# Routing slots placed by TensorE and rows scaled by ScalarE in the shared-expert stage

## The edit

TensorE now forms whole slot numbers in PSUM: a strictly triangular matrix times the one-hot rows, plus ones times the counts of earlier tiles, plus ones times a base for each expert. The counts come from two narrower bf16 scans on each partition. VectorE picks each token's own value a quarter at a time, and GpSimd reads the indices from `slot_i` directly. ScalarE multiplies the token rows by their scores, four instructions a batch, at fixed places of its program. VectorE multiplies the shared result by its gate before the routing steps of a group and adds it to the residual behind them. The expert numbers of the slot tiles are worked out in four parts, with the casts behind the last group. The first rows are loaded ahead of the first weights.

```diff
+    by_expert = [sb(f"by_expert{n}", [P, X * m], BF16) for n, m in enumerate((T7, TB))]
+    upto = [sb(f"upto{n}", [P, 1 + X * m], BF16) for n, m in enumerate((T7, TB))]
+    count, carry, first_base, last_base = (sb(n, [P, X], BF16) for n in ("count", "carry", "first_base", "last_base"))
...
+            load(0)
             sp.dma_start(gu_all(sw_raw, 0), gu_all(sw_d, 0)).then_inc(gu_in[0], 16)
-            load(0)
...
-                    wait(pe, "summed_out", 2)
-                    wait(pe, "rank_out", 2)
-                if k == 3:
-                    wait(pe, "summed_out", NQ)
-                    wait(pe, "rank_out", NQ)
+                    wait(pe, "count_out", 1)
+                if k in (3, 4):
+                    wait(pe, "picked", 2 * k - 4)
...
-            def rank_and_count(q):
+            def count_tokens():
                 wait(pe, "made", 4)
+                wait(pe, "counts_ready", 1)
                 wait(pe, "chosen", PB)
-                wait(pe, "summed_out", q)
-                wait(pe, "rank_out", q)
+                pe.matmul(pT[:, 1, 0:X], ones[:, :], count[:, :], start=True, stop=True).then_inc(s["counted"], 1)
+
+            def place(q):
+                wait(pe, "bases_ready", 1)
+                out = pT[:, q % 2, :].rearrange("p (t x) -> p t x", x=X)
+                parts = [(0, q * QT, min(T7, (q + 1) * QT), first_base)]
                 if q == NQ - 1:
-                    wait(pe, "marked", PB + 1)
-                rhs = onehot[:, quarter(q), :].rearrange("p t x -> p (t x)")
-                pe.matmul(pT[:, 0, :], ones[:, :], rhs, start=True, stop=True)
-                pe.matmul(pT[:, 1, :], before[:, :], rhs, start=True, stop=True).then_inc(s["counted"], 1)
+                    parts.append((1, T7, NT, last_base))
+                pe.matmul(out, before[:, :], onehot[:, quarter(q), :], start=True, stop=False)
+                for n, lo, hi, base in parts:
+                    at = slice(lo - q * QT, hi - q * QT)
+                    own_tiles = slice(lo, hi) if n == 0 else slice(lo - T7, hi - T7)
+                    pe.matmul(out[:, at, :], ones[:, :], before_tile(n, own_tiles.start, own_tiles.stop), start=False, stop=False)
+                    mm = pe.matmul(out[:, at, :], ones[:, :], base[:, :].rearrange("p (o x) -> p o x", o=1).broadcast_to([P, hi - lo, X]),
+                                   start=False, stop=(n, lo, hi, base) == parts[-1])
+                mm.then_inc(s["placed"], 1)
...
+                if (k, after) == (0, "gu0"):
+                    h2_transpose(0)
+                if (k, after) == (0, "gu1"):
+                    logits(0)
+                    h2_transpose(1)
+                if (k, after) == (0, "gu2"):
+                    logits(1)
+                if (k, after) == (1, "gu0"):
+                    h2_transpose(2)
+                if (k, after) == (1, "dn3"):
+                    logits(2)
+                    h2_transpose(3)
+                if (k, after) == (1, "gu1"):
+                    logits(3)
+                if (k, after) == (1, "dn1"):
+                    count_tokens()
+                if (k, after) in ((2, "dn3"), (3, "gu0")):
+                    place(2 * k - 4)
+                    place(2 * k - 3)
...
+            def split_by_expert(n):
+                lo, hi = ((0, T7), (T7, NT))[n]
+                wait(act, "marked", (1, PB + 1)[n])
+                act.activation(by_expert[n][:, :].rearrange("p (x t) -> p t x", x=X), onehot[:, lo:hi, :], ACT.Copy).then_inc(s["split_out"], 1)
...
+            def scale():
+
+                i = scaled[0]
+                scaled[0] += 1
+                n = i % R
+                wait(act, "scored", 1)
+                act.wait_ge(to_scale_in[n], (i // R + 1) * 16)
+                for t in range(G):
+                    x = to_scale[n][:, t, :]
+                    act.activation(x, x, ACT.Copy, scale=score[:, i * G + t:i * G + t + 1]).then_inc(s["row_scaled"], 1)
+
+            scale_at = [(2, 0), (2, 1), (2, 2), (3, 0), (3, 2), (4, 3), (4, 0), (4, 2), (5, 3), (5, 0), (5, 2),
+                        (6, 3), (6, 0), (6, 2), (7, 3), (7, 1)]
...
-                wait(pool, "row_scaled", 2 * k + 2)
+                wait(pool, "slots_out", k * G // QT + 1)
+                wait(pool, "row_scaled", G * (k + 1))
                 for t in range(G):
-                    pool.indirect_dma_start(out=xs_d, out_offset=bass.IndirectOffsetOnAxis(ap=where[k % R][:, t:t + 1], axis=0),
+                    pool.indirect_dma_start(out=xs_d, out_offset=bass.IndirectOffsetOnAxis(ap=slot_i[:, k * G + t:k * G + t + 1], axis=0),
                                             in_=to_scale[k % R][:, t, :], in_offset=None).then_inc(scattered[k % R], 16)
...
-            def add(k):
+            def chunk(k, j):
+                product(k, j)
+                product_rest(k, j)
+
+            def gate_result(k):
                 if k == 0:
                     wait(dve, "gb_in", 16)
                 wait(dve, "down_done", chunks(k, 3))
+                wait(dve, "y_added", k)
                 dve.tensor_tensor(gated[:, :, :], pY[:, :, :], gb[:, k // 2:k // 2 + 1, :].broadcast_to([P, G, E]), ALU.mult).then_inc(s["y_out"], 1)
+
+            def add_result(k):
...
-            def sum_copy(q):
-                wait(dve, "counted", q + 1)
-                dve.tensor_copy(tile_sum[:, :, quarter(q)], pT[:, 0, :].rearrange("p (t x) -> p x t", x=X)).then_inc(s["summed_out"], 1)
-
-            def scan_counts():
-                wait(dve, "summed_out", NQ)
-                flat = tile_sum[:, :, :].rearrange("p x t -> p (x t)")
-                link(dve.tensor_tensor_scan(upto[:, :, :].rearrange("p x t -> p (x t)"), flat, flat, 0.0, ALU.add, ALU.max))
-
-            def expert_starts():
-
-                total = upto[:, :, NT - 1]
-                link(dve.tensor_copy(count[:, 0:1], upto[:, 0, NT - 1:NT]))
-                link(dve.tensor_tensor(count[:, 1:X], total[:, 1:X], total[:, 0:X - 1], ALU.subtract))
...
+            def scan(n):
+                wait(dve, "split_out", n + 1)
+                dve.tensor_tensor_scan(upto[n][:, 1:], by_expert[n][:, :], by_expert[n][:, :], 0.0, ALU.add, ALU.max).then_inc(s["upto_done"], 1)
+
+            def counts():
+
+                wait(dve, "upto_done", 2)
+                link(dve.tensor_tensor(carry[:, :], at_end(0), at_start(1), ALU.subtract))
+                link(dve.tensor_tensor(count[:, :], carry[:, :], at_start(0), ALU.subtract))
+                dve.tensor_tensor(count[:, :], count[:, :], at_end(1), ALU.add).then_inc(s["counts_ready"], 1)
+
+            def tiles_of_experts():
+
+                wait(dve, "counted", 1)
+                dve.tensor_scalar(tiles_i[:, :], pT[:, 1, 0:X], float(P - 1), None, ALU.add).then_inc(s["count_out"], 1)
+                wait(dve, "count_out", 1)
                 link(dve.tensor_scalar(tiles_i[:, :], tiles_i[:, :], P.bit_length() - 1, None, ALU.logical_shift_right))
                 link(dve.tensor_scalar(tiles_f[:, :], tiles_i[:, :], 1.0, None, ALU.max))
+
+            def expert_starts():
+
                 link(dve.tensor_tensor_scan(tiles_upto[:, :], tiles_f[:, :], tiles_f[:, :], 0.0, ALU.add, ALU.max))
                 link(dve.tensor_tensor(start_f[:, :], tiles_upto[:, :], tiles_f[:, :], ALU.subtract))
...
+                link(dve.tensor_tensor(first_base[:, :], start_f[:, :], at_start(0), ALU.subtract))
+                dve.tensor_tensor(last_base[:, :], first_base[:, :], carry[:, :], ALU.add).then_inc(s["bases_ready"], 1)
+
+            def pick(q):
+
+                wait(dve, "placed", q + 1)
+                dve.tensor_tensor(own[:, :, :], pT[:, q % 2, :].rearrange("p (t x) -> p t x", x=X), onehot[:, quarter(q), :], ALU.mult).then_inc(s["picked"], 1)
+                wait(dve, "picked", q + 1)
+                link(dve.tensor_reduce(slot_f[:, quarter(q)], own[:, :, :], AX.X, ALU.add))
+                dve.tensor_copy(slot_i[:, quarter(q)], slot_f[:, quarter(q)]).then_inc(s["slots_out"], 1)
...
-                M = SLOT_TILES // 2
+                M = SLOT_TILES // 4
...
+            def tile_slots():
+
+                link(dve.tensor_copy(start_i[:, :], start_f[:, :]))
+                link(dve.tensor_scalar(expert_i[:, :], expert_f[:, :], 1.0, None, ALU.subtract))
+                link(dve.tensor_scalar(third_i[:, :], expert_i[:, :], float(THIRD_MUL), None, ALU.mult))
+                link(dve.tensor_scalar(third_i[:, :], third_i[:, :], THIRD_SHIFT, None, ALU.logical_shift_right))
+                link(dve.scalar_tensor_tensor(third_i[:, :], third_i[:, :], -float(SLOTS), expert_i[:, :], ALU.mult, ALU.add))
...
+            scan(0)
             chunk(0, 0)
-            chunk(0, 1)
+            product(0, 1)
             choose(0)
+            product_rest(0, 1)
+            mark_chosen(0)
+            choose(1)
             chunk(0, 2)
-            choose(1)
+            mark_chosen(1)
             for k in range(1, NG + 1):
```

(140 more changed lines are left out.)

35 lines of the change are left out of this document (4 added, 31 removed).

## The program it belongs to

```python
h = _layernorm(x) * (1 + ca) + sa
x = x + ga * _L0_attn_ref(h, W_qkv, W_out)
h = _layernorm(x) * (1 + cb) + sb
...
shared_out = _swiglu(x, shared_gate_w, shared_up_w, shared_down_w)
logits = x @ gate_w
topk_ids = jnp.argmax(logits, axis=-1)
scores = jax.nn.sigmoid(jnp.max(logits, axis=-1))[:, None]
xs = x * scores
tokens_per_expert = jnp.zeros((E,), jnp.int32).at[topk_ids].add(1)
order = jnp.argsort(topk_ids)
g = _grouped_mm(xs[order], routed_gate_w, tokens_per_expert)
u = _grouped_mm(xs[order], routed_up_w, tokens_per_expert)
routed_out = _grouped_mm(jax.nn.silu(g) * u, routed_down_w, tokens_per_expert)[jnp.argsort(order)]
...
x = x + gb * (shared_out + routed_out)
```

## Where the time went without the edit

| what | value |
| --- | --- |
| device time, median of 3 runs | 1501.42 us (1498.04 to 1505.55) |
| the profiled execution's own time | 1501.54 us |
| its span in the profile | 1499.9 us |
| busy: TensorE, VectorE, ScalarE, GpSimd | 88%, 49%, 46%, 48% |
| last matmul of attention, first matmul of `shared_first` | 641.52, 651.26 us |
| h_lo of groups 3 and 4 | 729.97, 756.27 us |
| slots cast to integers (slot_i) | 743.65 us |
| ScalarE on a 128x256 tile: copy, scale and shift from per-row operands | 384 ns, 588 ns |
| VectorE scaling a batch, 128x1024 | 1225 ns each |
| TensorE's waits for the logits, for the first tile sums | 2.29, 1.73 and 0.98 us |

### One profiled run, no edit

The page is one execution under the profiler, slowest core; times in us unless marked ns, Lnnn a source line. Parts: engine busy times, 40 slices in busy tenths (PEclk is TensorE's granted clock), DMA queues, the critical chain, the costliest instruction groups (busy, mean ns, idle before and its releaser), DMA issues. The chain is left out here.

```text
span 1499.9 us, 31629 instructions
## 1 busy us (share of the span) xinstructions
PE 1326.4 (88%) x10034; PEld 1122.0 (75%) x10037; DVE 739.8 (49%) x1529; ACT 691.1 (46%) x1228; POOL 719.3 (48%) x570
## 2 busy tenths in 40 slices
PE   4787889999999999959797779999999999969997
PEld 2676777888878787857676658888888878858886
DVE  3666766666676667554856522222222222206666
ACT  2565757777777677733222223333333333313332
POOL 1222534453535353550076766566574765224664
PEclk8898999999999999978898879999999999989998
DMA  6700020202021120052054454535453544233443
GB/s 210 234 2 2 22 71 16 78 21 70 21 70 50 40 71 20 28 141 63 15 179 140 130 197 169 172 137 182 167 182 126 182 169 140 98 99 95 144 141 112
DMA packets 97054, 157.68 MB, mean 105 GB/s; under 512 B 7512, under 2 KB 75096, under 8 KB 96864
## 3 DMA queue, kind: packets, MB, share of 16 engines
q1 hardware_dynamic: 61584, 98.91, 19.8%
q0 software_dynamic: 11008, 33.57, 7.0%
q10 hardware_dynamic: 24400, 24.39, 5.1%
HBM read 103.85 MB, written 52.99 MB: 105 GB/s over the span
## 5 line engine op out<-in xcount | busy, mean ns | idle before, releaser
L1791 POOL TENSOR_TENSOR w_hi<-raw,nought 128x1024 fp32r<-128x1024 f32 x62 | 117.4, 1893 | 153.9 <-DMA raw<-in_rw 143.3
L1931 DVE TENSOR_TENSOR r_prod<-r_U,r_act_g 128x512 f32<-128x512 f32 x84 | 58.1, 692 | 234.4 <-ACT r_act_g L1889 234.4
L708 POOL TENSOR_SCALAR_AFFINE_SELECT A<-A 128x1536 f32<-128x1536 f32 x64 | 100.7, 1574 | 143.4 <-ACT A L642 143.3
L1846 PE MATMUL r_D<-w_down,LG 128*128 x672 | 159.1, 380 | 1.5 <-ACT LG L1903 1.5
L1793 POOL TENSOR_TENSOR w_lo<-raw,w_hi 128x1024 fp32r<-128x1024 f32 x62 | 147.5, 2378 | 4.9
L1889 ACT ACTIVATE r_act_g<-r_G 128x512 f32<-128x512 f32 x84 | 50.2, 597 | 216.1 <-PE r_U L91 216.1
L1846 PEld LDWEIGHTS r_D<-w_down,LG 128*128 128x128 f32 x672 | 121.1, 190 | 15.1 <-issue 2.2
L1217 POOL DMA_INDIRECT slot_rows<-f_sw_raw,f_where x64 | 70.9, 1108 | 93.3 <-DVE f_where L1355 73.5
L688 POOL TENSOR_TENSOR qz<-qT,k_sums 128x512 f32<-128x512 f32 x33 | 42.1, 1275 | 133.1 <-DVE k_sums L769 133.1
L1925 DVE TENSOR_TENSOR x_lo<-r_X,x_hi 128x256 fp32r<-128x256 f32 x84 | 35.6, 424 | 123.0 <-ACT x_hi L1880 122.9
L642 ACT ACTIVATE A<-pS 128x1536 f32<-128x1536 f32 x64 | 92.2, 1441 | 0.0
(11 more groups left out here) (272 smaller groups left out, 3948.2 us busy)
## 6 DMA issues: line engine op xcount, KB each, us to landing
raw<-in_rw SPq DMA_DIRECT2D x64, 512.0 KB, 5.4
w_down<-in_rw SPq DMA_DIRECT2D x32, 512.0 KB, 3.8
slot_rows<-X SPq DMA_DIRECT2D x24, 512.0 KB, 6.2
r_rows<-slot_rows ACTq DMA_DIRECT2D x44, 256.0 KB, 2.9
slot_results<-LG ACTq DMA_DIRECT2D x42, 256.0 KB, 3.0
X<-in_x SPq DMA_DIRECT2D x8, 1024.0 KB, 12.1
f_sw_raw<-h_rows POOLq DMA_DIRECT2D x16, 512.0 KB, 4.5
out<-s_res SPq DMA_DIRECT2D x16, 512.0 KB, 3.1
```

The source lines that it names most:

```text
L708: pool.affine_select(out=a, in_=a, compare_op=ALU.is_ge, fill=0.0, base=0, pattern=[[0, 12], [1, P]], channel_multiplier=-1).then_inc(s["s ...
L1791: pool.tensor_tensor(w_hi[:, slot, w], raw[k][:, w], nought[:, :].broadcast_to([P, W3]), ALU.add).then_inc(w_lead, 1)
L1846: mm = pe.matmul(pD[:, 0:E], aT[k % 2][:, j, :], w_down[:, bass.ds(slot, 1), j * E:(j + 1) * E].rearrange("p a w -> p (a w)"), start=j == ...
```

## Timing with the edit

Run time went down by 1.7%.

The changed kernel takes 1474.56 us (median, 1473.71 to 1477.95) against 1499.88 us before. The ratio is 0.9829 with a 95% interval of 0.98 to 0.9858: 25 us or 1.7% faster. The span in the profile went from 1499.9 to 1473.4 us, and the stages behind `shared_first` moved forward as a whole: GpSimd enters the routed stage at 840.83 us instead of 867.25, 26.4 us earlier. That is the whole gain.

What follows compares the result with a forecast made beforehand. GpSimd's scatters were taken to pace the shared-expert stage's second half. Groups (22 to 27 us), opening (4 to 8) and last group (3 to 5), less small costs, were summed to 30 to 36 us: 1,468 us, range 1,459 to 1,482.

Steps and rivals of the forecast that it cites:

- the likeliest case: Whole kernel: 1,468 us, from a sum of 30 to 36 us off; faster by over 0.5% was given chance 0.94.
- the opening: Start of the shared-expert stage: rows loaded first, waits on logits and tile sums gone, 4 to 8 us more.
- the groups: Shared-expert stage: groups of four chunks fall from 25.5 to 20 to 21 us; five give back 22 to 27 us.
- the last group: End of the shared-expert stage: the final group of chunks gives 3 to 5 us more.
- The earlier start of the scatters: GpSimd in the shared-expert stage: first scatter near 718 instead of 749.86, 32 us earlier, last start near 822.
- GpSimd's chain set the end on both sides: Shared-expert stage, second half: GpSimd's 16 batches set the pace, last scatter at 857.71 before and near 822 after.
- The pace of the batches: GpSimd's scatters in the shared-expert stage: 6.5 us a batch after the change, against 6.7 us before.
- ScalarE's in-order waits: Scaling on ScalarE in the shared-expert stage: three beats are 19.5 us; with the waits, 20 to 21 us a group.
- The waits on the tile sums: Start of the shared-expert stage: these waits go, as part of a gain of 4 to 8 us.
- the gap of 5.8 us: GpSimd's batches in the shared-expert stage: the gap the tile table made near 808 goes; no separate size given.
- the small costs: Shared-expert stage: about 3 us of placing matmuls and 1.2 us of casts behind the final group are added.
- its sign of being wrong: Shared-expert stage: ScalarE's scaling between silu and next chunk waits for each load; group 27 us, kernel about 1,510 us.

## Review

### Why the prediction was right in its time and wrong in several of its steps

**The time.** The forecast was 1,468 us with a range of 1,459 to 1,482; measured were 1474.56 us, 25 us off instead of the 33 of the likeliest case. The forecast's own terms add up to 25 to 36 us, not to the 30 to 36 that it gave. That the time fell into the range is partly luck: the opening and the groups gave less than forecast, and the last group gave 7 to 9 us more.

**The main cause.** Before, VectorE ran three things in one in-order program: the chunks of the shared expert, the scaling of each batch that GpSimd scatters, which waits until the batch's rows are loaded, and wide routing steps. Each waited behind the others. In group 5 the table of slot-tile experts took the place of a scaling, and GpSimd stood idle 5.80 us. In group 7 the last scaling waited for its load until 851.32 us, and the rest of chunk 2, the table (4.6 us) and the last chunk all stood behind it:

```profile
813.28 0.98 POOL L1217 DMA_INDIRECT slot_rows<-f_sw_raw,f_where  x1 [5.80 <-DVE f_where L1355]
```

```profile
851.32 1.23 DVE L1354 TENSOR_TENSOR f_sw_raw<-f_sw_raw,score 128x1024 f32<-128x1024 f32 x1 [2.71 <-DMA f_sw_raw<-h_rows]
...
854.82 1.75 DVE L1336 TENSOR_TENSOR f_tile_sum<-f_iota_f,f_start_f 128x1536 f32<-128x1536 f32 x1
```

The change separates them, and that gave about half of the gain or more without the earlier start. With the first scatter at 748.7 us (before: 749.9) and with gating and table as before, but with the scalings on ScalarE, the kernel took 1485.8 us, against 1501.8 of the kernel before beside it. That is 16 us of the 27 that the whole change gives against the same runs; in the entry into the routed stage it is 13.1 of 26.4. These 13.1 us are 1.2 of start, 6.2 over fifteen batches (96.9 instead of 103.0) and 5.7 behind them (8.6 instead of 14.4). The trace shows how: while ScalarE waits for the last load, VectorE is already at the table.

```profile
840.13 1.75 DVE L1403 TENSOR_TENSOR f_after<-f_iota_f,f_start_f 128x1536 f32<-128x1536 f32 x1
```

```profile
842.37 1.70 ACT L1166 ACTIVATE f_sw_raw<-f_sw_raw,score 128x256 f32<-128x256 f32 x4 [2.88 <-DMA f_sw_raw<-h_rows]
```

Which part of the separation does it, the other engine or the other places of the scalings, is not shown: a run of the kernel before with nothing but the scalings moved was not made. The other engine is not needed: with the scaling back on VectorE, at the places of the change and with all else changed, the kernel took 1474.3 us, no loss at all. With the table alone in four parts the kernel before took 1495.7 us, 6.4 us less.

TensorE's waits fit this. Before, it waited 20.6 us for the gated result; four of the five waits, 13.8 us, are for a gating that stands in VectorE's program right behind a scaling, three times with a wait for the load ahead of it. In the run just told, with the scaling on ScalarE and the gating where it was, 1.5 us are left, and with the scaling back on VectorE and the gating ahead of it none. That these waits are not a price by themselves shows with the table alone in four parts: they were 23.0 us there, and the kernel was faster all the same.

**The earlier start of the scatters** was the prediction's main reason. Its moment was right, 718 us forecast and 721.1 measured, 28.8 us earlier than before. Its worth was not: it was taken over nearly whole into the end. With the scatters alone held back to 744.5 us, and their scalings with them, the kernel took 1482.9 us, so 23 us of start bought 8.3 us. The step that failed is the one that let GpSimd's chain set the end on both sides: started late it still runs at its own pace (fifteen batches in 95.2 us, with 3.0 us of waits for ScalarE). Started early it does not: GpSimd waits 15.2 us for ScalarE, whose scalings stand in the groups, and groups 4 to 6 take 18.6 to 19.7 us each.

**The pace of the batches** was given as 6.5 us. It was 107.1 us for fifteen, 7.1 us each, with those 15.2 us of waits, and the last scatter started at 833.0 us where 822 was forecast. The mechanism was in the prediction, among the costs of ScalarE's in-order waits, and a group was priced at 20 to 21 us with it. Groups 4 to 6 were better than that (18.6 to 19.7), group 2 far worse (31.2): its third scaling waits 9.70 us for a load that GpSimd issues only behind the first scatter, and group 3's rounded rows stand behind it. With that scaling moved behind those rows and behind silu and copy of the chunk that follows, the kernel took 1468.8 us. So this placement cost 5.8 us; the kernel missed the likeliest time by 6.6. The five groups from 2 to 6, from one remainder of the rows (h_lo) to the next, gave back 16.5 us (127.5 to 111.1), not 22 to 27.

**The opening** was to give 4 to 8 us and gave none: group 2 starts at 703.86 us, before at 703.54. The waits on the tile sums did go (group 1 takes 22.4 instead of 27.0 us), but the new reordering of the one-hot rows by expert takes 8.46 us on ScalarE ahead of the first silu (667.23 instead of 660.31 us), and group 0 takes 27.9 instead of 22.2 us. The step that failed is that this new instruction, and the scan of 3.90 us on VectorE behind it, had no term in the sum. With the reordering made shorter (3.33 us) the kernel took 1475.5 us, no less, and group 0 26.9 us: GpSimd's subtract then runs beside the scan and takes 3.72 us instead of 0.74, and TensorE waits 3.73 us for GpSimd. With the reordering on VectorE the kernel took 1478.4 us. How the 5.7 us of group 0 split between the two instructions stays open.

**Gating first** had no term, and the table only the gap of 5.8 us that it makes in GpSimd's chain. Taken back together they cost 6.3 us with the scatters early (1480.8 us). With the scatters late they cost 2.9 us, within the noise of the two runs.

**The last group and the small costs.** The last group is 11.6 us shorter where 3 to 5 were forecast; the 4.6 us of table that left it are part of that. The placing matmuls take 4.5 us for the earlier-tile counts alone, where about 3 were priced for all, and the casts behind the last group 1.2 us, as said. What the prediction named as its sign of being wrong, a group of 27 us through ScalarE's order, did occur, once, in group 2 (31.2 us).

### What to carry to other kernels

When two chains share an in-order engine, the wait that the profile shows is not the price of either: take the shared steps apart on one side first, and count the gain once. Here TensorE's waits for the gated result went away when the scaling left VectorE, and also when the gating was put ahead of a scaling that stayed. When a chain is started earlier, ask what sets the end next; here 23 us of start were worth 8. A step that waits for a DMA in an in-order program belongs behind everything that does not need that data: three instructions further down gave 5.8 us.

### What the runs showed of the hardware

**Strides on bf16.** ScalarE's copy of 1024 elements a partition takes 1.02 us in this kernel (h_hi). The copy of 1792 bf16 elements that writes in steps of 112 bytes takes 8.46 us, 4.7 ns an element; reading in steps of 64 bytes and writing in order it takes 3.33 us, 1.9 ns. The 256-element piece falls likewise from 1.37 to 0.66 us. No bf16 copy with both sides in order was run. TensorE is hit too: a 512-column matmul whose moving operand (the counts of earlier tiles) is read in steps of 112 bytes takes 1.09 us, one in order 0.38 us:

```profile
711.14 1.09 PE L1062 MATMUL f_pT<-f_upto,f_ones 128*128 128x512 bf16 x1
712.04 0.40 PE L1063 MATMUL f_pT<-f_first_base,f_ones 128*128 128x512 bf16 x1
712.28 0.38 PE L1058 MATMUL f_pT<-onehot,f_before 128*128 128x512 bf16 x1
```

The Trainium skill, "ScalarE: Activation LUTs", section "What ACT_TABLE_LOAD costs", has ScalarE at one element a cycle and lane for bf16 and fp32 alike. The in-order fp32 copies of this trace agree (1.02 us for 1024, 1.0 ns an element with the fixed part), and the stepped bf16 ones do not: there the measured 8.46 and 3.33 us decide. The Trainium skill, "SBUF — State Buffer", section "Door 1: The DMA port swizzle (why `[64,N]` ≈ `[32,N]`)", says that accesses which leave a 16-byte line each time pay for it. Both step sizes here leave the line with every element and both are slow, which agrees. The stepped write cost more than twice the stepped read here.

**VectorE against GpSimd.** A GpSimd subtract of 128x256 that takes 0.74 us with VectorE idle took 3.20 us in the kernel after and 3.72 us with the reordering in order, each time beside the 3.90 us scan:

```profile
664.76 3.90 DVE L1360 TENSOR_TENSOR_SCAN f_upto<-f_by_expert 128x1792 bf16<-128x1792 bf16 x1 [9.90 <-ACT f_by_expert L1149]
```

```profile
665.97 3.20 POOL L1234 TENSOR_TENSOR sw_lo<-f_sw_raw,sw_hi 128x256 fp32r<-128x256 f32 x1
```

The Trainium skill, "SBUF — State Buffer", section "Who interferes with whom", says that a VectorE instruction with two SBUF inputs contends with a GpSimd instruction that reads SBUF, and that whichever comes first blocks the other. The scan reads `by_expert` as both inputs, and the trace agrees: the subtract ends at 669.17, 0.5 us behind the scan's 668.66.
